# Differential attention: q's loads are issued ahead of k's stores

### What is the reference?

```python
q = (x @ Wq.T).reshape(B, T, 2, nh // 2, hd)
k = (x @ Wk.T).reshape(B, T, 2, nh // 2, hd)
v = (x @ Wv.T).reshape(B, T, nh // 2, 2 * hd)
q, k = (_rms_norm(q), _rms_norm(k))
cos, sin = _rotary_cos_sin(T, hd)
q, k = (_apply_rotary(q, cos, sin), _apply_rotary(k, cos, sin))
q1, q2 = (q[:, :, 0], q[:, :, 1])
k1, k2 = (k[:, :, 0], k[:, :, 1])
scale = 1.0 / jnp.sqrt(jnp.asarray(hd, x.dtype))
y1 = _causal_attn(q1, k1, v, scale)
y2 = _causal_attn(q2, k2, v, scale)
y = (y1 - lambda_full * y2).reshape(B, T, D)
return y @ Wproj.T
...
```

### What was edited?

SP issues the two loads of q of each batch directly behind q's three stores, and k's three stores after them. The waits of each piece stay with it, so SP now waits for q's stores to land before it goes on to k's stores. The transfers themselves, their sizes and their buffers are the same.

```diff
             for c in range(NB):
                 store_q(c)
+                load(c, Q, stq, qT)
                 store_k(c)
-                load(c, Q, stq, qT)
                 load(c, K, stk, kT)
                 if c + 2 < NB:
                     load_x(c + 2)
```

### Where does the old version spend its time?

How to read it: one execution, slowest core, us unless ns; L and a number is a source line. 1 busy time by engine, 2 the same in 40 slices (tenths; PEclk the granted TensorE clock), 3 DMA queues, 4 the chain that set the end, 5 groups by cost and what they waited for, 6 DMA issues and landing times. The chain is left out here.

```text
span 3753.1 us, 71829 instructions
## 1 busy us (share of the span) xinstructions
PE 3249.2 (87%) x22102; PEld 1669.8 (44%) x22102; DVE 2474.3 (66%) x7102; ACT 2279.7 (61%) x3088; POOL 1540.3 (41%) x1810
## 2 busy tenths in 40 slices
PE   5888888488888888759827999999999999999979
PEld 2444444134344444435523444444444444444446
DVE  3545554577667667323366888888888888888754
ACT  4666665055445445512256888888888888888723
POOL 2434333424444343346663443443443443433433
PEclk8989999599999999979968999999999999999979
DMA  4443533322212212044530000000000000000001
GB/s 92 95 90 83 102 74 69 79 50 56 52 44 60 57 38 58 18 109 137 142 100 16 0 8 0 8 0 8 0 8 0 8 0 8 0 3 6 0 12 34
DMA packets 172037, 161.88 MB, mean 43 GB/s; under 512 B 17246, under 2 KB 155761, under 8 KB 171728
## 3 DMA queue, kind: packets, MB, share of 16 engines
q1 hardware_dynamic: 162736, 142.14, 16.7%
q0 software_dynamic: 9088, 16.88, 1.3%
HBM read 92.26 MB, written 68.52 MB: 43 GB/s over the span
## 5 line engine op out<-in xcount | busy, mean ns | idle before, releaser
L524 ACT ACTIVATE ga_PT<-ga_S 128x1024 f32<-128x1024 f32 (+1 forms) x384 | 336.9, 881 | 345.1 <-PE ga_S L356 344.9
L2560 PE MATMUL lb_H<-lb_x,lb_w 128*128 (+1 forms) x1024 | 513.8, 604 | 0.5 <-issue 0.5
L2680 POOL TENSOR_TENSOR lb_y<-lb_ao,XC 128x512 f32<-128x512 f32 x128 | 163.3, 1276 | 807.0 <-ACT lb_ao L2640 807.0
L2569 PE MATMUL lb_FF<-lb_h,lb_w 128*128 128x512 f32 x1024 | 460.3, 592 | 0.0
L730 DVE TENSOR_REDUCE ga_bm<-ga_S 128x8 f32<-128x1024 f32 x256 | 309.7, 1220 | 207.9 <-PE ga_S L382 204.3
L2647 ACT ACTIVATE lb_h<-lb_H,lb_prm 128x512 f32<-128x512 f32 x512 | 351.7, 687 | 100.0 <-PE lb_H L2560 84.8
L2705 DVE TENSOR_SCALAR lb_z<-lb_M,lb_mv,lb_rstd 128x128 f32<-128x128 f32 x1024 | 349.7, 404 | 33.1 <-POOL lb_rstd L2671 11.0
L2569 PEld LDWEIGHTS lb_FF<-lb_h,lb_w 128*128 128x128 f32 x1024 | 194.6, 190 | 244.9 <-issue 215.4
L1463 POOL TENSOR_SCALAR_AFFINE_SELECT da_PT<-da_PT 128x1024 f32<-128x1024 f32 x128 | 146.7, 1146 | 328.1 <-ACT da_PT L1393 328.0
L2671 POOL TENSOR_TENSOR lb_rstd<-lb_rstd,half 128x4 f32<-128x4 f32 x256 | 259.4, 1013 | 37.0 <-issue 0.2
L2697 DVE BATCH_NORM_STATS2 lb_stats<-lb_M 128x6 f32<-128x128 f32 x1024 | 228.1, 285 | 36.7 <-PE lb_M L2542 22.0
(11 more groups left out here) (331 smaller groups left out, 7066.9 us busy)
## 6 DMA issues: line engine op xcount, KB each, us to landing
moe_w<-experts_dram SPq DMA_DIRECT2D x39, 384.0 KB
da_qT<-da_stq SPq DMA_DIRECT2D x32, 384.0 KB, 6.9
da_kT<-da_stk SPq DMA_DIRECT2D x32, 384.0 KB, 8.4
ga_qT<-ga_stq SPq DMA_DIRECT2D x32, 384.0 KB, 5.9
moe_x<-moe_xs SPq DMA_DIRECT2D x39, 258.0 KB
tc_g<-moe_ys SPq DMA_DIRECT2D x32, 256.0 KB, 3.1
da_stq<-da_parts SPq DMA_DIRECT2D x16, 384.0 KB, 2.6
da_stk<-da_parts SPq DMA_DIRECT2D x16, 384.0 KB, 2.4
```

Of the source, the lines that this page charges most:

```text
L524: act.activation(PT[:, n % RING, :, lo:hi], score_banks(u)[:, :, 0:hi - lo], ACT.Exp, scale=SCALE).then_inc(probs, 1)
L2560: pe.matmul(H[:, k % 2, :], w1[:, k, :], x1_of(i), start=True, stop=True).then_inc(h_filled, 1)
L2569: pe.matmul(FF[:, :], w2[:, k, :], h[:, k, :], start=(k == 0), stop=(k == KC - 1)).then_inc(ff_filled, 1)
```

### How fast was the old version?

| | |
|---|---|
| median of 3 runs | 3759.26 us (3749.01 to 3759.45) |
| the profiled execution | 3754.9 us, span 3753.1 us |
| PE, DVE, ACT, POOL busy | 87%, 66%, 61%, 41% of the span |
| the differential attention | up to about 655 us |
| q1, the DMA queue of all loads and stores of SP | 142.14 MB, 16.7% of 16 engines' span |
| loads of q, issue to landing | 6.9 us (median of 32) |
| loads of k, issue to landing | 8.4 us (median of 32) |

### Did it help?

Slower: a run takes 0.66% more time than it did.

The changed kernel took 3781.29 us (median of 8 runs, 3776.79 to 3785.19) where the kernel before took 3756.83 us in the same comparison. The ratio is 1.0066 with a 95% interval of 1.0055 to 1.0077, so it is slower by about 25 us. The profiled execution took 3771.39 us with a span of 3769.6 us, 16.5 us over the span of before.

The account below looks back on a forecast made before the run. Loads were taken to set the pace in the differential attention; 3 us for 14 batches, 3.4 for batch 0 and about 1.8 for batch 1 made 8 us slower: 3767 us, range 3754 to 3783.

Parts of the forecast that it names:

- the strongest way to slower: Differential attention: k's stores land later behind queued loads, pause 3 us not 1.8, 1.2 more per batch, 3786; slower overall 0.33.
- the sum: Differential attention: added transfer times and pauses up to the first scores, before against after; 8 us slower over all batches.
- That the loads pace each batch: Differential attention, first 650 us: PE waits for loads before the scores, 4.21 us in batch 2; shifts count once per batch.
- The terms of one batch: Batch 2 after the change: 105.6 + 5 + 2.1 + 1.8 + 5 + 1.6 + 0.6 = 121.7 us at first scores.
- the hole: Queue of loads and stores, batch 2: pause of about 1.8 us while the k load waits for k's stores to land.
- The loss per batch: First scores later by 0.2 us in batch 2, 3 for 14 like it; batch 0 3.4, batch 1 about 1.8.

### Why the prediction missed the size of the loss but held the direction

**The main cause.** The change put the loads of q of each batch ahead of the stores of k, in the same queue of SP, and the kernel became 25 us slower (3757 to 3781); 20.5 us of this stand in the differential attention in the pair of traces. Of these 14.9 are the round trip through HBM, from the first store of q to the first scores: k's stores stand behind q's loads in the queue. The last of them lands 6.8 us after its issue, and the k load waits for that while nothing moves for about 2 us. From the third k store's issue to the k load's it is 6.85 us per batch, before 3.56. With SP's wait for q's stores alone, and the order of before, it was 3.72 us and the kernel 3764 us, against 3759 before and 3781 changed. With one of q's two loads ahead of k's stores and one behind them the kernel took 3732 us, faster than both. The Trainium skill says the same of the order, in "DMA: Bandwidth & Descriptors", "Queues, rings and completion order": on each DMA engine the descriptors are taken in the order of the ring. The trace agrees: the k stores' rate of 360 to 398 GB/s shows only behind 4.2 us of q's loads, though they were issued early in them.

**The forecast.** It was 3767 us, likeliest within 0.3%, with 3786 as the strongest way to slower. The kernel came out at 3781, slower by 0.66%, an outcome that had been given a chance of 0.33. The loss was 24.5 us where the sum had 8; the time is inside the stated range, 3754 to 3783, but near its upper end.

**That the loads pace each batch: right.** Ahead of the first scores of a batch PE waited 3.3 us before the change and 4.2 after it (50.1 and 63.1 us over 15 waits), and each delay came back in the next batch's stores.

**The terms of one batch: right in their sum in batch 2, each one somewhat off.** From the last q store's issue to the first scores I had 19.8 us, and it was 19.6. q's loads took 4.2 us and not 5, k's stores 3.0 and not 2.1, the hole about 2 and not 1.8, k's loads and x 6.4 and not 6.6, and from their last bytes to the scores it was 0.2 and not 0.6. That these errors cancel is luck. The sum also took the scores to wait for all of x's bytes behind k's loads. With x moved ahead of k's loads in the kernel before, the scores came 0.65 us later per batch, not 0 as by that reading; the term stood on both sides of the comparison and dropped out.

**The loss per batch: mis-sized.** The prediction set it against batch 2 of the kernel before alone and found 0.2 us. That batch was among the slowest: 20.61 us from q's first store to the scores, and 20.57 after the change, where the mean of batches 2 to 15 was 19.90. The mean after is 20.50, so the loss is 0.6 per batch, 8.4 for 14 where I had 3. Batch 1 lost 3.6 and not 1.8, and batch 0 2.9 and not 3.4; with SP's wait alone they lost 0.7 and 1.4. Together 14.9 and not 8.

**What was missing: TensorE's clock.** PE goes on at the lower level (0.50 granted, 1.2 GHz) after the wait for the loads. The piece from the scores to the next batch's stores took 16.7 us with no drop, 18.2 at a mean of 0.91 and 19.5 at 0.83. In the changed kernel's trace the slower ones were more frequent, 8 of 14 above 18.7 us where 3 were before: 258.65 us for the 14 became 262.88, and the last batch's remainder grew by 2.2 with its mean clock down from 0.90 to 0.83. That is 6.4 us that no term of the sum held. That the longer waits of PE make these pieces slower is not shown. With SP's wait alone the waits were as before (50.7 us over 15, before 50.1), and yet the 14 pieces took 260.78 us and the remainder 2.2 more than before. In the changed kernel waits of 3.25 and 3.27 us were followed by pieces of 18.15 and 19.57. The Trainium skill has in "TensorE: Matmul & The Clock Gate", Part 1, that the throttled state is the default and activity releases it. The trace agrees: PE had been busy 0.35 of 3.40 us ahead of a stretch at 0.50.

**The way to slower that was named**, that k's stores land later than summed behind the full queue, with 3786 us, had the right place but not the amount: it wanted a hole of 3 us, and batch 2 shows about 2. The time came near it by luck, with the clock's share and a loss per batch that the sum had too small.

**Left open.** The stages behind took 4 us less in the changed kernel's trace and the medians differ by 4 us more than the traces' stage; neither was traced to a cause. How much of the 6.4 us of the clock comes with the change, and how much differs from one execution to the next, is open, as each kernel has one trace. Whether a queue of their own would free k's stores wasn't tried.

### What carries over to other kernels?

When a store, a wait for it and a load of the same data are on the critical path, ask what else stands in that queue: here 768 KB of loads ahead of the stores made the last one land 6.9 us after its issue and not 3.0 (medians of 16), and the queue then ran dry until the load was issued. Put ahead only as much independent work as fits before the store is ready, and keep the rest to issue right behind it, as cover for its landing: one of two loads ahead and one behind was 27 us faster than both behind, and both ahead 25 slower. Even then two slices of 0.5 us were nearly empty. Size a loss on the mean of all the batches, and price the slow clock after a wait beside the wait itself.

### What did the runs show that I had not expected?

The load of x, 256 KB, ahead of k's loads and not behind them cost 17.6 us in the kernel before and nothing in the changed one, where k's loads wait for the landing of k's stores in any case. In the kernel before the scores had seemed to start as its bytes ran out, but ahead of k's loads it made them 0.65 us later per batch, so behind them it had not been holding them back by all of its 1.6 us.

A shorter wait of PE can give back more than itself. With one of q's two loads ahead of k's stores, six of the 14 pieces from the scores to the next batch's stores took 16.7 us with the clock at 1.00: four after waits of 0.82 to 0.94 us, two after 1.94 and 2.20. Three others, after waits of 1.59, 1.85 and 2.26, took 18.1 to 18.5 us, and all after longer waits, in this kernel, before and in the changed one, 18.1 to 19.6. The pieces were 11.3 us of the gain, beside 17.0 in the round trips.
